# A fused attention and mixture-of-experts layer on eight cores: the attention stage's instruction order from a static reckoning, and small work regrouped among the engines

## What was changed

`program()` no longer takes units in twos. A class `Pace` keeps a running estimate of TensorE's and ScalarE's clocks, from constants for each kind of event, and `pick` chooses the next event: scores, a product, or a job. Several events are split: the first block's statistics on VectorE (L) from ScalarE's part of them (LS, half a step later), the same for the second layernorm (OS), N's reciprocal into four quarters (NR) and the product (NA), dealt out one after each following score unit, and routing (RA into RA, RB, EZ, WZ; P into P, PB, PC). GpSimd normalises blocks 20 to 79, which VectorE did. ScalarE does the value casts of three out of four token tiles (tt < 3), VectorE those of the last. In a projection's list R and V events alternate. In the code `pe` is TensorE, `a_` ScalarE, `v` VectorE and `g_` GpSimd.

```diff
     for tt in range(4):
-        out += [("R", i, g, tt + 1, 0), ("R", i, g, tt + 1, 1), ("V", i, g, tt, 0), ("V", i, g, tt, 1)]
+        out += [("R", i, g, tt + 1, 0), ("V", i, g, tt, 0), ("R", i, g, tt + 1, 1), ("V", i, g, tt, 1)]
+class Pace:
+    JOB = {"R": 1.85, "V": 1.85, "T": 0.55, "O": 1.85, "T2": 0.55, "G": 0.3, "LAT": 0.45, "P": 0.2, "IT": 0.4}
+    HOP, SWITCH, SCORE, VALUE, EXP = 0.13, 0.1, 0.06, 0.115, 0.185
+    def __init__(self):
+        self.pe = self.act = self.free = 0.0
+        self.exp, self.ready, self.value_at = {}, {}, {}
+        self.tile = None
+    def turn(self, kind):
+        if self.tile != kind and "S" in (self.tile, kind):
+            self.pe += self.SWITCH
+        self.tile = kind
+    def score(self, n, w, masked):
+        self.pe = max(self.pe, self.exp.get(n - 2, 0.0) + self.HOP)
+        self.turn("S")
+        self.pe += self.SCORE * w
+        self.act = max(self.act, self.pe + 0.3, self.value_at.get(n - 4, 0.0) + self.HOP) + 0.17 + self.EXP * w
+        self.exp[n] = self.act + 0.11
+        self.ready[n] = self.exp[n] + (0.45 if masked else 0.0)
+    def value(self, n, w, last):
+        self.pe = max(self.pe, self.ready[n] + self.HOP, self.free)
+        self.turn("V")
+        self.pe += self.VALUE * w
+        self.value_at[n] = self.pe + 0.17
+        if last:
+            self.act = max(self.act, self.pe + 0.3) + 1.16
+            self.free = self.pe + 1.8
+    def job(self, k):
+        self.turn("V")
+        self.pe += self.JOB.get(k, 0.0)
+    def pick(self, n, behind, late, early):
+        if n is None and early:
+            return "J"
+        s = max(self.pe, self.exp.get(n - 2, 0.0) + self.HOP) if n is not None and len(behind) < 4 else None
+        v = max(self.pe, self.ready[behind[0][3]] + self.HOP, self.free) if behind else None
+        if late:
+            return "S" if s is not None and s <= self.pe + 0.01 and self.act - self.pe < 0.9 else "J"
+        if s is not None and s <= self.pe + 0.15:
+            return "S"
+        if v is not None and v <= self.pe + 0.15:
+            return "AV"
+        if early and self.act - self.pe > 0.9:
+            return "J"
+        if s is None or v is None:
+            return "AV" if s is None else "S"
+        return "S" if s <= v else "AV"
...
         if s == 16 * i + 15:
             yield ("N", i, pr)
+            after.extend([("NR", i, pr, c) for c in range(4)] + [("NA", i, pr)])
...
-                more.append((0.02, (0.95, 0.95, 0.7)[g], [("T", x) for x in range(first, last)]))
+                hi = (0.95, 0.95, 0.7)[g]
+                half = 0.5 * (hi - 0.02) / (last - first)
+                more.append((0.02, hi, [("T", x) for x in range(first, last)]))
+                more.append((0.02 + half, hi + half, [("LS", x + 2) for x in range(first, last)]))
...
-                    for y, it in enumerate((("O", j, 0), ("O", j, 1), ("N2", j), ("T2", j), ("G", j))):
+                    for y, it in ((0, ("O", j, 0)), (1, ("O", j, 1)), (1.5, ("OS", j)), (2, ("N2", j)), (3, ("T2", j)),
+                                  (4, ("G", j))):
...
-                more.append((0.55, 1.0, [("RA", i - 1)]))
-                more.append((0.65, 1.0, [("P", i - 1)]))
-                more.append((0.78, 1.0, [("IT", i - 1)]))
+                for at, it in ((0.53, "RA"), (0.57, "RB"), (0.61, "EZ"), (0.65, "P"), (0.66, "WZ"), (0.70, "PB"),
+                               (0.74, "PC"), (0.80, "IT")):
+                    more.append((at, 1.0, [(it, i - 1)]))
...
-            for x in range(0, len(units), 2):
-                now = units[x:x + 2]
-                for u in now:
+            due = list(units)
+            while due or todo:
+                now = done / total
+                late = bool(todo) and todo[0][0] < now - 0.1
+                early = bool(todo) and (todo[0][0] < now + 0.2 or not due)
+                choice = ck.pick(n if due else None, behind, late, early)
+                if choice == "S":
+                    u = due.pop(0)
                     yield ("S", n) + u
+                    ck.score(n, weigh(u), u[2] >= 16 * u[0])
+                    if u[2] >= 16 * u[0]:
+                        yield ("M", n) + u
                     behind.append(u + (n,))
                     n += 1
                     done += weigh(u)
-                for u in now:
-                    if u[2] >= 16 * u[0]:
-                        yield ("M", n - len(now) + now.index(u)) + u
-                while todo and (todo[0][0] < done / total):
-                    yield from item(todo.pop(0)[1])
+                    if after:
+                        yield after.pop(0)
+                elif choice == "AV":
+                    u = behind.pop(0)
+                    ck.value(u[3], weigh(u[:3]), u[2] == 16 * u[0] + 15)
+                    yield from finish(u)
+                else:
+                    it = todo.pop(0)[1]
+                    ck.job(it[0])
+                    yield from item(it)
                     yield from kv()
-                while len(behind) > 2:
-                    yield from finish(behind.pop(0))
-            while todo:
-                yield from item(todo.pop(0)[1])
-                yield from kv()
...
+                    elif k == "LN" and ev[1] >= 20:
+                        n = ev[1]
+                        r = n % 2
+                        g_.wait_ge(S["a_rs"], n + 1)
+                        g_.wait_ge(S["p_t"], n - 1)
+                        if n == 20:
+                            g_.wait_ge(S["d_xn"], 20)
+                        g_.tensor_scalar(xn[r][:, :], xs[x_buf(n)[0]][:, :, :], mv1[r][:, 0:1], rs1[r][:, 0:1],
+                                        ALU.subtract, ALU.mult).then_inc(S["d_xn"], 1)
...
-                if k == "L":
+                if k == "LS":
...
+                elif k == "V" and ev[2] < 3:
...
+                    for x in range(2):
+                        dst = vext[mv % 2][:, x, 2 * a:2 * a + 2, :].rearrange("p b (a d) -> p b a d", d=64)
+                        c = a_.copy(dst[:, :, 0:3:2, :], src[:, :, x, :, :])
+                    c.then_inc(S[f"pj{b}"], 1)
...
-                elif k == "LN":
+                elif k == "LN" and ev[1] < 20:
...
+                elif k == "NR":
+                    i, pr, c = ev[1:]
+                    x = 8 * i + pr
                     v.wait_ge(S["d_n"], x + 1)
                     v.wait_ge(S["a_n"], x + 1)
-                    v.reciprocal(dn[:, :], dn[:, :]).then_inc(S["d_rc"], 1)
-                    v.wait_ge(S["d_rc"], x + 1)
+                    v.reciprocal(dn[:, 128 * c:128 * (c + 1)], dn[:, 128 * c:128 * (c + 1)]).then_inc(S["d_rc"], 1)
+                elif k == "NA":
+                    i, pr = ev[1:]
+                    x = 8 * i + pr
+                    v.wait_ge(S["d_rc"], 4 * (x + 1))
```

More of the change, by code:

```diff
@@ L139, in item @@
             if n == 0:
-                yield ("L", 0)
-                yield ("L", 1)
+                for x in range(2):
+                    yield ("L", x)
+                    yield ("LS", x)
                 yield ("LN", 0)
@@ L151, in item @@
                 yield ("L", n + 2)
+                if n < 20:
+                    yield ("LS", n + 2)
             yield ("T", n) + pj.one()
@@ L180, in item @@
             yield it + pj.one()
-        else:
+        elif k != "LS" or it[1] < 80:
             yield it
@@ L208, in program @@
     behind = []
+    after = []
+    ck = Pace()
     def weigh(u):
@@ L265, in program @@
                     done += weigh(u)
-                for u in now:
-                    if u[2] >= 16 * u[0]:
-                        yield ("M", n - len(now) + now.index(u)) + u
-                while todo and (todo[0][0] < done / total):
-                    yield from item(todo.pop(0)[1])
-                    yield from kv()
-                while len(behind) > 2:
-                    yield from finish(behind.pop(0))
-            while todo:
-                yield from item(todo.pop(0)[1])
-                yield from kv()
+                    if after:
[8 more added lines that the diff above has]
+                    yield from item(it)
+                    yield from kv()
     while behind:
         yield from finish(behind.pop(0))
+    yield from after
     def close(j):
-        return [("O", j, 0), ("O", j, 1), ("N2", j)]
+        return [("O", j, 0), ("O", j, 1), ("OS", j), ("N2", j)]
     last = {1: close(12) + close(13),
@@ L289, in program @@
             7: [("RA", 3)],
-            9: [("P", 3)],
-            10: [("GX", 1, 0)],
-            11: [("GX", 1, 1)],
+            8: [("RB", 3)],
+            9: [("EZ", 3), ("P", 3)],
+            10: [("GX", 1, 0), ("WZ", 3), ("PB", 3)],
+            11: [("GX", 1, 1), ("PC", 3)],
             12: [("IT", 3)],
@@ L935, in _ @@
                     i, b, kb = ev[1:]
-                    pe.wait_ge(S["d_rt"], 18 * (i + 1))
+                    pe.wait_ge(S["d_rt"], 18 * i + 17)
```

(34 more changed lines are left out.)

## What the kernel has to compute

```python
h = layernorm(x)
q, k, v = rope(h @ Wq), rope(h @ Wk), h @ Wv           # 16 heads of 64
k_full, v_full = concat(k, lat_k @ W_lk), concat(v, lat_v @ W_lv)
scores = einsum('bhtd,bhsd->bhts', q, k_full) / 8      # masked by page ends
x = x + (softmax(scores) @ v_full) @ W_out
h = layernorm(x)
p, e = softmax of the top 2 of h @ Wg                  # 8 experts
x = x + sum over the 2 of p * ((silu(h @ W1[e]) * (h @ W2[e])) @ W3[e])
```

## Baseline

| | |
|---|---|
| median of 3 runs | 3109.38 us (3108.81 to 3257.34) |
| profiled execution, its own time | 3091.28 us |
| span of its slowest core (core 5) | 3089.7 us |
| spans of all cores | 3040.5 to 3089.7 us |
| mean granted TensorE clock, core 5 | 0.941 |
| busy: TensorE matmul, ScalarE, VectorE, GpSimd | 2504.9, 1656.7, 1537.3, 422.4 us |

### One profiled run, no edit

How to read it: one execution, slowest core, us unless ns; L and a number is a source line. 1 busy time by engine, 2 the same in 40 slices (tenths; PEclk the granted TensorE clock), 3 DMA queues, 4 the chain that set the end, 5 groups by cost and what they waited for, 6 DMA issues and landing times.

```text
span 3089.7 us, 68977 instructions; the slowest of 8 cores (3040.5 to 3089.7 us)
## 1 busy us (share of the span) xinstructions
PE 2504.9 (81%) x24086; PEld 1561.1 (51%) x24118; DVE 1537.3 (50%) x2752; ACT 1656.7 (54%) x2374; POOL 422.4 (14%) x521
## 2 busy tenths in 40 slices
PE   3567687788888788888988888876998999999982
PEld 2334343333334333333333333236888889988882
DVE  4567675565555544333432232134564564655645
ACT  2223243455656567676677778964454554554541
POOL 1111111001001000000200001002212212222203
PEclk8788898899999999999999999998999999999996
DMA  6555744335535335432422325930989989988949
GB/s 162 116 163 156 203 140 145 119 127 174 164 101 169 115 120 159 155 109 77 151 88 91 94 88 119 204 90 26 148 153 170 154 153 162 162 157 150 178 113 318
DMA packets 251257, 436.03 MB, mean 141 GB/s; under 512 B 26153, under 2 KB 147113, under 8 KB 250928
## 3 DMA queue, kind: packets, MB, share of 16 engines
q0 software_dynamic: 149648, 200.84, 33.3%
q1 hardware_dynamic: 101280, 230.79, 24.6%
HBM read 449.82 MB, written 116.39 MB: 183 GB/s over the span
## 4 chain that ended last, share of the span: by engine, by line
PE 50%; DMA 13%; issue 12%; ACT 12%; DVE 11%; POOL 1%; ACTq 0%; DVEq 0%; SPq 0%; another core or an unknown queue 0%; POOLq 0%
ACT probs L1046 10%; PE pAV L900 8%; PE PJ L842 8%; DMA w_sb<-w 8%; PE pS L974 7%; PE PJ L850 6%; PE pS L879 6%; PE pS L988 4%; PE pAV L974 3%; PE pAV L988 3%; DVE st L1121 2%; PE PJ L910 2%; DVE dn L1190 2%; PE PJ L953 2%; DVE tt L1139 1%
## 5 line engine op out<-in xcount | busy, mean ns | idle before, releaser
L1046 ACT ACTIVATE probs<-pS 128x1024 bf16<-128x1024 f32 (+3 forms) x1280 | 1065.2, 895 | 438.5 <-PE pS L879 430.2
L900 PE MATMUL pAV<-probs,vr 128*128 128x512 bf16 (+3 forms) x2560 | 603.4, 358 | 0.7 <-DVE probs L1178 0.6
L879 PE MATMUL pS<-qT,kr 64*128 64x512 bf16 (+3 forms) x2560 | 416.5, 358 | 159.6 <-ACT probs L1046 135.8
L974 PE MATMUL pS<-xT,w_sb 128*128 128x0 bf16 x5632 | 366.0, 221 | 40.6 <-issue 24.0
L879 PEld LDWEIGHTS pS<-qT,kr 64*128 64x128 bf16 x2560 | 119.3, 94 | 489.1 <-issue 477.3
L974 PEld LDWEIGHTS pS<-xT,w_sb 128*128 128x128 bf16 x5632 | 330.5, 99 | 51.0 <-issue 47.6
L900 PEld LDWEIGHTS pAV<-probs,vr 128*128 128x128 bf16 x2560 | 214.0, 99 | 264.9 <-issue 119.7
L1139 DVE TENSOR_TENSOR tt<-PJ,tab 128x1024 bf16<-128x1024 f32 x160 | 195.5, 1223 | 282.9 <-PE PJ L842 272.0
L1178 DVE TENSOR_TENSOR probs<-probs,mask 128x256 bf16<-128x256 bf16 x512 | 147.2, 292 | 360.8 <-ACT probs L1046 358.0
L842 PE MATMUL PJ<-xnT,wk_sb 128*128 128x512 bf16 x1024 | 264.4, 406 | 53.7 <-ACT xnT L1029 23.0
L850 PE MATMUL PJ<-wv_sb,xnT 128*128 128x256 bf16 x2048 | 260.2, 283 | 58.2 <-DVE xto L1157 39.2
(11 more groups left out here) (149 smaller groups left out, 2504.2 us busy)
## 6 DMA issues: line engine op xcount, KB each, us to landing
w_sb<-w POOLq DMA_DIRECT2D x64, 1024.0 KB, 27.8
vr<-v_scr SPq DMA_DIRECT2D x160, 384.0 KB, 4.4
kr<-k_scr SPq DMA_DIRECT2D x160, 256.0 KB, 3.6
xs<-xt SPq DMA_DIRECT2D x64, 512.0 KB, 4.9
w_sb<-w POOLq DMA_DIRECT2D x16, 2048.0 KB, 43.1
y_scr<-ysb SPq DMA_DIRECT2D x128, 256.0 KB, 7.3
v_scr<-vext POOLq DMA_DIRECT2D x64, 384.0 KB, 3.4
k_scr<-kab POOLq DMA_DIRECT2D x64, 256.0 KB
```

Source lines behind the costliest of these rows:

```text
L879: m = pe.matmul(pS[n % 2][:, hh, off:512], kr[c % NKV][hs, ks], qt[hs, pr % 2, off:512])
L900: m = pe.matmul(pAV[:, hh, off:512], vr[c % NKV][:, s % 8, 64 * hh:64 * hh + 128], probs[n % 4][:, hh, off:512], start=False, stop=(s == 1 ...
L974: m = pe.matmul(pUV[slot][:, x, :].shape_from_register(sr[gg]), w[:, kc, 128 * fc:128 * (fc + 1)], xT[:, kc, 512 * gg:512 * (gg + 1)].shap ...
L1046: a_.activation(probs[n % 4][:, :, off:512], pS[n % 2][:, :, off:512], AF.Exp, scale=SCALE).then_inc(S["a_e"], 1)
```

## On the chip

| | before | after |
|---|---|---|
| median of 4 runs | 3119.80 us (3108.81 to 3257.34) | 2936.38 us (2915.17 to 3027.91) |
| profiled execution, its own time | 3091.28 us | 2915.17 us |
| span of its slowest core | 3089.7 us (core 5) | 2913.6 us (core 0) |
| attention ends, median of the cores | 2050 us | 1857 us |
| from there to the core's end, median | 1025 us | 1041 us |

The ratio is 0.94, with a 95% interval of 0.93 to 0.9501: faster. The end of attention is read from the profiled execution by counting the 1280 exponentials in windows of the trace, core by core, in steps of 2 us.

What follows compares the result with a forecast made beforehand. The prediction took TensorE to bound attention, with it and ScalarE losing time through fixed order. From 3109 us it took 134 for waits and added 15 for alternation: 2990 us, in 8 of 10 cases between 2890 and 3095.

Steps and rivals of the forecast that it cites:

- attention is bound by TensorE: Attention, 250 to 2270 us: TensorE busy 1681 of 2020 us, ScalarE 1217; neither full, losing time through fixed order.
- 60% of five named waits: TensorE in attention: waits for exponentials, pAV evictions, two for transposed blocks, normalised attention; 134 of 222.7 us would go.
- ScalarE's 182.5 us before the logarithm: ScalarE in attention stood 182.5 us until VectorE had a block's variance, ready scores behind; the pair moves half a step later.
- the reciprocal in quarters lets masks and evictions through: VectorE in attention: the whole reciprocal holds it 3.353 us at a time, masks and evictions queued; quarters let them through.
- VectorE gains from losing the normalisation and the casts: VectorE loses normalisation of blocks 20 to 79 (0.806 us each) and three quarters of value casts (0.419 us each).
- the casts would be 80 us on ScalarE: ScalarE in attention: 192 value casts at some 0.4 us, estimated 80 us, against 803 us free; little charged.
- finer alternation costs 15 us: TensorE in attention: 15 us added back to the forecast for alternating more finely between kinds of work.
- The rival's price: Slower case, attention: 640 broken pairs of score units at 0.17 us each, 109 us; slower by over 2%, chance 0.11.
- its other half: Slower case, attention: with ScalarE late from the casts, few waits vanish; about 3190 us in all, chance 0.11.
- all after attention stays the same: The part of the kernel after 2270 us: claimed to stay the same, no change in time.

## Looking back

### Why the prediction was right in its direction, and where its sum was off

The main cause: the change lets TensorE and ScalarE stop waiting for each other in attention, by two means that are worth about the same and add up. The order of scores, products and jobs by a reckoning of ScalarE's backlog, put alone into the kernel before, ended attention 87 us earlier (2050 to 1963 us), and taken alone out of the changed kernel cost 85 (1857 to 1942). The splits and moves of small work (ScalarE's part of the statistics half a step later, the reciprocal in quarters, routing in parts, normalisation on GpSimd, value casts on ScalarE) make up the other 106 to 108 us. On the slowest core TensorE's idle time in attention fell from 330 us (1908 less 1577.8 busy) to 111 (1714 less 1603.4).

The two means act differently, by the medians of the cores. With the splits in place, the order took the place of a fixed one (two units of scores at a time, jobs at fixed shares, products two units behind). It took TensorE's idle time from 263 us to 116 and raised its busy time from 1534 to 1595 us, as scores and products alternate more often. With the order in place, the splits took idle time from 180 us to 116 and lowered busy time from 1638 to 1595 us for the same matmuls, while the granted clock went from 0.95 to 0.98.

Point by point:

- That attention is bound by TensorE, with ScalarE and it losing time to each other through fixed order: right. The 133.2 us that scores waited for exponentials became 7.5, and about half of the gain is the order.
- That 60% of five named waits, 134 of 222.7 us, would go: mis-sized. Of the five, 29.7 us are left (7.5 for exponentials, 22.2 for transposed blocks), so 193 went, or 87%; and TensorE's idle time fell by 219 us in all, as the list of named waits never held all of it. The forecast had 2990 us, the measured median is 2936.
- That ScalarE's 182.5 us before the logarithm of a block's variance hold up ready scores: right. It fell to 18.6 us. With ScalarE's small parts put back beside VectorE's statistics, ScalarE's wait rose from 37.0 to 150.3 us (140 to 2000 us of each run), TensorE's score waits from 7.5 to 49.9, and attention ended 32 us later. So 113 us of ScalarE's waiting were worth 32 on the path: its wait for scores fell meanwhile from 341.3 to 275.2 us, time in which it had no scores to work on anyway.
- That the reciprocal in quarters lets masks and evictions through: right in direction by one execution, in which attention ended 24 us later with the reciprocal whole again; the times of the whole kernel, 2930.55 and 2937.14 us, do not tell it from the change. Waits for masks did not grow; those for the rotations of the projections did, by 16 us.
- That VectorE gains from losing the normalisation and the casts: wrong as a gain. With both back on VectorE the time was the same (attention ends at 1856 us against 1857). VectorE had time to spare (796 us busy in 1714 of attention), and GpSimd takes 3.802 us where VectorE took 0.806.
- That the casts would be 80 us on ScalarE at little price: they took 62.1 us, and putting them back (with the normalisation) gained nothing, so no price is seen.
- That finer alternation costs 15 us: this term was mis-sized too. With the fixed order, two units at a time, in place of the reckoned one, and everything else of the change kept, TensorE was busy 1534 us in attention; with the change 1595, 61 more; with a fixed order of one unit at a time 1637, 103 more. Against the kernel before the growth looks like 26 us only (1577.8 to 1603.4), as the splits took 44 off again. The rival's price for breaking up all pairs of score units, 109 us, was thus near what single units cost; its other half, that few waits vanish, did not happen.
- That the sum missed by 54 us only is in part luck: it took 59 us too little off the named waits and charged some 46 too little for alternation, and the 44 us by which busy time fell were in no term.
- That all after attention stays the same: nearly. It took 1041 us at the median core against 1025. In eight other kernels with the same experts it took 1014 to 1034, so a difference of 16 us is of the size of the spread between executions.

One reading needs care. The wait for exponentials, which the prediction ranked first, fell to 6.4 us with the fixed order of one unit at a time as well, and TensorE's idle time with it, from 263 us for two at a time to 166; yet that kernel was no faster than with two (0.9676 of before against 0.9659) and 3% slower than the changed one. Its busy time had grown by 103 us. A wait that disappears, and even idle time that does, is a gain only as far as busy time does not grow for it. The reckoned order has the better of both: 50 us less idle time than single units and 42 less busy time, the latter at a higher granted clock.

Left open: some 23 us of the splits, routing in parts above all, were not isolated (the projections' list in twos alone moved the end of attention by 3 us). And what the granted clock gave is not separated: before, with TensorE idle in 17% of attention, it was 0.94 there, a part of it at 1.2 GHz; after, idle in 6%, it was 0.98, nearly all at 2.4 GHz; the mean of a projection's matmul fell from 406 to 395 ns. That the 43 to 44 us of busy time that went with the splits are the clock's is likely, and not shown.

### What to carry to other kernels

Where two engines feed each other and a third kind of work fills in, place the filler where the other engine's backlog is longest, not at fixed shares: that alone was worth 85 us of 3100 here. A finer but fixed grain was worth nothing, as it added to busy time what it took off idle time; compare both, not waits alone. Where an engine works in order, keep its small instructions away from the moment their input is made: half a step later cost nothing here, and undoing it ended attention 32 us later. Parts that ease the same wait need not add up one by one (ScalarE's small parts, the whole reciprocal and the two moves cost 32, 24 and no us singly and 83 together here, from single executions), so undo them together before calling an account closed.

### What the runs showed of the hardware

The mask on VectorE, with two inputs in SBUF, took 281 to 294 ns in all 512 cases before. With GpSimd normalising it took up to 1922 ns, 339 in the mean. A stretch of the changed kernel's timeline:

```profile
639.77 0.73 POOL L774 DMA_DIRECT2D v_scr<-vext  x1 [2.08 <-ACT vext L1126]
...
640.25 1.63 DVE L1274 TENSOR_TENSOR probs<-probs,mask 128x256 bf16<-128x256 bf16 x1 [2.27 <-ACT probs L1143]
...
640.53 3.79 POOL L748 TENSOR_SCALAR xn<-xs,mv,rs 128x1024 bf16<-128x1024 f32 x1
...
641.81 1.27 DVE L1220 BATCH_NORM_STATS2 st<-xs 128x6 f32<-128x512 f32 x2
...
642.03 0.48 PE L985 MATMUL pAV<-probs,vr 128*128 128x384 bf16 x2 [0.52 <-DVE probs L1274]
```

The mask is stretched to 1.63 us and TensorE waits for it; the statistics behind it, with one input in SBUF, run beside GpSimd at their usual speed (0.679 us in the mean of the run, 0.681 before). With the normalisation back on VectorE the mask took 294 ns at most. The stretch has a phase: of the masks that the timeline lists singly, 13 took 0.60 to 1.92 us beside a normalisation, and each ended 1.32 to 1.44 us after the normalisation's start; 22 that began 1.1 us or more into one took their usual 0.27 to 0.29 us. The Trainium skill, "SBUF — State Buffer", section "Who interferes with whom", says that a VectorE instruction with two SBUF inputs contends with a GpSimd one that reads SBUF, and that issue order decides which of the two is blocked; of VectorE's two-port modes it says that the first holds the shared pair of ports for its whole instruction. The trace agrees that the two meet, but only in part on how: in the stretch above the mask began first by the records (spans on GpSimd are rough) and was held up all the same, and no mask was held for the whole of a normalisation's 3.8 us. The price was small: 19 us of VectorE's time (166.2 against 147.2). TensorE waited for masks 22.8 us, 31 times of 512, and with the normalisation back on VectorE 19.1 us, 28 times, so little of that wait seems to be the stretch.
